# Graph kernel on one Trainium2 core: a chunked search before the first pass, and weight columns dealt to column groups in passes two to four

**Profile.** How to read it: one execution, slowest core, us unless ns; L and a number is a source line. 1 busy time by engine, 2 the same in 40 slices (tenths; PEclk the granted TensorE clock), 3 DMA queues, 4 the chain that set the end, 5 groups by cost and what they waited for, 6 DMA issues and landing times.

```text
span 12016.5 us, 159456 instructions
## 1 busy us (share of the span) xinstructions
PE 7819.2 (65%) x44902; PEld 5671.3 (47%) x44902; DVE 6687.7 (56%) x18838; ACT 1841.9 (15%) x1636; POOL 8160.1 (68%) x8452
## 2 busy tenths in 40 slices
PE   5999899899776666667666665766666500321325
PEld 3775565667554555545555544545555400321324
DVE  8996111221566666666666666766666601553557
ACT  5997000000011111111111111111111000000000
POOL 5452774667577777767777776777777567777771
PEclk8998999999788887878778787888788755665667
DMA  3442554889400000010000001000000021222221
GB/s 93 144 144 101 156 160 114 260 255 290 110 13 13 13 13 13 13 16 13 13 13 13 13 13 16 13 13 13 13 13 13 10 41 33 62 49 44 62 50 38
DMA packets 655610, 746.87 MB, mean 62 GB/s; under 512 B 265849, under 2 KB 395675, under 8 KB 655109
## 3 DMA queue, kind: packets, MB, share of 16 engines
q10 hardware_dynamic: 199808, 395.94, 10.2%
q0 software_dynamic: 267776, 156.25, 8.8%
q1 hardware_dynamic: 187654, 190.17, 5.2%
HBM read 566.06 MB, written 175.70 MB: 62 GB/s over the span
## 4 chain that ended last, share of the span: by engine, by line
POOL 52%; PE 18%; issue 17%; DVE 3%; DMA 0%; ACT 0%; SPq 0%; DVEq 0%; POOLq 0%; ACTq 0%
POOL work L832 52%; PE ps L999 13%; PE ps L933 1%; PE ps L1068 1%; PE ps L1151 1%; PE ps L1031 0%; PE ps L1162 0%; PE ps L1179 0%; PE ps L1046 0%; PE ps L1127 0%; DVE nodes L1643 0%; PE ps L1185 0%; PE ps L1177 0%; SPq L637 0%; DVE work L1563 0%
## 5 line engine op out<-in xcount | busy, mean ns | idle before, releaser
L832 POOL DMA_INDIRECT work<-tab_sp,nodes x4992 | 4726.7, 947 | 1724.3 <-issue 1520.6
L1046 PE MATMUL ps<-work 128*128 128x192 f32 x9984 | 2669.1, 411 | 1908.8 <-DVE work L1711 1869.8
L1046 PEld LDWEIGHTS ps<-work 128*128 128x128 f32 x9984 | 1990.8, 232 | 2484.8 <-issue 1464.0
L1938 DVE TENSOR_TENSOR work<-work,ps 128x192 f32 x4992 | 1744.2, 349 | 710.2 <-PE ps L1046 359.2
L832 POOL DMA_INDIRECT work<-tab_att,nodes x1664 | 1604.2, 964 | 627.0 <-issue 627.0
L1031 PE MATMUL ps<-work,wk 128*32 128x144 f32 x10080 | 1757.8, 327 | 2.3 <-DVE work L1938 2.3
L1711 DVE TENSOR_TENSOR work<-work,ps 128x512 f32<-128x512 f32 x1248 | 855.0, 685 | 1342.8 <-DMA work<-tab_sp,nodes 1312.4
L1363 ACT ACTIVATE work<-zero 128x2496 f32<-128x2496 f32 x318 | 725.4, 2282 | 5450.6 <-PE ps L1031 5445.2
L1031 PEld LDWEIGHTS ps<-work,wk 128*32 128x32 f32 x10080 | 1146.0, 124 | 556.8 <-issue 363.3
L1926 DVE TENSOR_TENSOR work<-work,ps 128x384 f32<-128x384 f32 x2496 | 1363.7, 547 | 0.0
L999 PE MATMUL ps<-nodes,work 128*96 128x400 fp8e4 (+1 forms) x6958 | 1249.4, 335 | 62.5 <-DVEq L1889 62.5
(11 more groups left out here) (276 smaller groups left out, 6299.5 us busy)
## 6 DMA issues: line engine op xcount, KB each, us to landing
nodes<-counts_d ACTq DMA_DIRECT2D x639, 550.0 KB, 4.7
counts_d<-nodes SPq DMA_DIRECT2D x50, 2475.0 KB, 8.4
work<-tab_sp,nodes POOLq DMA_INDIRECT x4992, 2.4
work<-edge_rows SPq DMA_DIRECT2D x112, 320.0 KB
edge_rows<-work ACTq DMA_DIRECT2D x104, 320.0 KB, 2.2
work<-tab_att,nodes POOLq DMA_INDIRECT x1664
work<-tab_gcn,nodes POOLq DMA_INDIRECT x704
work<-tab_h,idx POOLq DMA_INDIRECT x576
```

The source lines that it names most:

```text
L832: pool.indirect_dma_start(out=rows(p, r)[:, t, 0:ROW[p]], out_offset=None, in_=TABLE[p], in_offset=bass.IndirectOffsetOnAxis(ap=place, axi ...
L1046: last = nc.tensor.matmul(moment_place(t), u0[:, s % 2, t % SUB, :], vb[:, t % AHEAD, :, :].rearrange("p k j -> p (k j)"), start=True, sto ...
L1938: v.tensor_tensor(to, to, got, ALU.add).then_inc(mom_added.sem, 1)
```

**Old kernel.**

- median of 3 runs: 12021.71 us
- profiled execution, and its span: 12018.31 us, 12016.5 us
- set-up, gin1: 0 to 158, 158 to 1088 us
- gin2: 1241 to 2042 us
- gcn1, gcn2: 2147 to 2606, 2657 to 3116 us
- sp1, sp2, sp3: 3220 to 5257, 5360 to 7400, 7500 to 9540 us
- collect and apply: 9660 to 12016 us
- busy: PE, DVE, ACT, POOL: 65%, 56%, 15%, 68% of the span

**Reference program.**

```
# 1: two GIN layers              (passes "gin1", "gin2")
agg = segment_sum(x[src], dst);  h = relu((agg + x) @ W1 + b1) @ W2 + b2;  h = relu(h)
agg = segment_sum(h[src], dst);  out = relu((agg + h) @ W3 + b3) @ W4 + b4
# 2: twice a normalised sum      (passes "gcn1", "gcn2")
x = segment_sum(x[src] * dinv[src] * dinv[dst], dst)
# 3: three spline convolutions   (passes "sp1" to "sp3")
msg = sum over 8 corners of basis * (x @ W[kernel])[src];  agg = mean over dst;  x = leaky(bn(agg + x @ R + b))
# 4: attention with 4 heads      (passes "collect", "apply"), and the output
```

**Change tried.**

**Set-up in chunks.** The 16 columns are searched as four chunks of 4 (`EARLY`). Only chunk 0 is searched, coded, transposed and copied before gin1. Chunks 1 to 3 are fetched, coded (`code_step`, 8 instructions each) and transposed column by column (`turn_late`, `late_column`) inside gin1's turns (`LATE`). The split of x (`split_step`, 5 instructions) moves into gin1's first turn. Seven of the 14 comparisons of sources move to the very start.

**gin2.** `high_mid` is multiplied in two halves of 64 columns: the high part into PSUM partitions 0 to 63, the middle part into 64 to 127, and the low part alternates between them by block: three matmuls of 64 weight columns where there were one of 128 and one of 64. Near halves go from 36 to 32 and the destinations that go through counts from 8400 to 8800 (21 to 22 units).

**gcn1 and gcn2.** The three 32-column parts of each block become three matmuls, dealt in turn to PSUM partitions 0, 32, 64 and 96. The accumulator therefore has 128 rows where it had 96: GpSimd clears 32 more, the transposes are of 128 rows and L1643's reduction adds four parts where it added three.

**Last gathers.** Those of the three padding tiles are left out in all passes (`skipped`).

```diff
+EARLY = 4
-NEAR_HALVES = {"gin1": 24, "gin2": 36, "gcn1": 22, "gcn2": 22}
+NEAR_HALVES = {"gin1": 24, "gin2": 32, "gcn1": 22, "gcn2": 22}
-DENSE_NODES = {"gin1": 9800, "gin2": 8400, "gcn1": PAIRS * PN, "gcn2": PAIRS * PN}
+DENSE_NODES = {"gin1": 9800, "gin2": 8800, "gcn1": PAIRS * PN, "gcn2": PAIRS * PN}
+TILES = -(-E // P)
+LATE = {q: (4 * q - 3, 4 * q - 2) for q in (1, 2, 3)}
+def skipped(p, k, close):
+
+    return ET - TILES if close and k == near_halves(p) - 1 else 0
...
             hold(pool, "pool", firsts_known, 1)
+            rows_of_tiles(0, EARLY)
+            hold(pool, "pool", edges_known, 1)
+            edges_of_chunk(0)
+            hold(pool, "pool", firsts_known, 2)
+            rows_of_tiles(EARLY, KCOLS)
...
                             pool.memset(acc[C:2 * C, cols], 0.0)
-                            pool.memset(acc[2 * C:3 * C, cols], 0.0).then_inc(acc_clear, 1)
+                            pool.memset(acc[2 * C:3 * C, cols], 0.0)
+                            pool.memset(acc[3 * C:P, cols], 0.0).then_inc(acc_clear, 1)
...
-                    for t in range(G):
+                    last = skipped(p, k, close) if isinstance(k, int) else 0
+                    for t in range(G - last):
...
-            def piece_product(p, c, r, landed, sides, bank):
+            def piece_product_by_columns(c, r, landed, bank):
...
+                left, right = (ps[at_:at_ + HID, bank, 0:UN].rearrange("p (g n) -> p g n", g=UNIT) for at_ in (0, HID))
+                for t in range(c * HIS, min((c + 1) * HIS, NT)):
+                    got = piece(r)[:, :, (t - c * HIS) * PN:(t - c * HIS + 1) * PN]
+                    even = t % 2 == 0
+                    if not even:
+                        nc.tensor.matmul(right, low[:, t, :], got, start=False, stop=False)
+                    nc.tensor.matmul(left, high_mid[:, t, 0:HID], got, start=(t == 0), stop=(t == NT - 1))
+                    last = nc.tensor.matmul(right, high_mid[:, t, HID:P], got, start=(t == 0), stop=(t == NT - 1))
+                    if even:
+                        last = nc.tensor.matmul(left, low[:, t, :], got, start=False, stop=False)
...
+            def piece_product_by_quarters(c, r, landed, bank):
...
+                for t in range(c * HIS, min((c + 1) * HIS, NT)):
+                    got = piece(r)[:, :, (t - c * HIS) * PN:(t - c * HIS + 1) * PN]
+                    for q in range(3):
+                        n = 3 * t + q
+                        at_ = n % QT * C
+                        to = ps[at_:at_ + C, bank, 0:UN].rearrange("p (g n) -> p g n", g=UNIT)
+                        last = nc.tensor.matmul(to, parts3g[:, t, q * C:(q + 1) * C], got, start=(n < QT),
+                                                stop=(n >= 3 * NT - QT))
...
+                        for q in LATE:
+                            if turn == LATE[q][0] and b % 8 == 4 and b < 64:
+                                code_step(q, b // 8)
+                        for q, n in late_here(turn, b, 2):
+                            late_column(q, n)
                         if k is None:
+                            if b % 6 == 5 and b // 6 < 5:
+                                split_step(b // 6)
                             continue
```

More of the change, by code:

```diff
@@ L557, in subs_after, with late_places, late_here, late_before @@
             return [divmod(m, SUBS) for m in range(first, last)]
+        def late_places(q):
+            return [(LATE[q][1] + n // 6, n % 6 // 2, n % 2, n) for n in range(2 * EARLY)]
+        def late_here(turn, at_, each):
+            return [(q, n) for q in LATE for t, s, u, n in late_places(q)
+                    if t == turn and at_ == (10 * s + 7 + 2 * u if each == 1 else 20 * s + 23 + 4 * u)]
+        def late_before(turn, f):
+            return sum((t, 10 * s + 7) < (turn, f) for q in LATE for t, s, u, n in late_places(q))
         def dense_blocks(e):
@@ L1005, in near_pass @@
                 ring = ring_of(p, True)
-                sides = [(high_mid, P), (low, HID)] if p == "gin2" else [(parts3g, 3 * C)]
                 pe.wait_ge(parts_ready, LINEAR.index(p) + 1)
@@ L1450, in _ @@
                 act.sem_inc(counts_out[h], 16)
-            for q in range(KCOLS // SUB):
-                for part, bank, n in ((code, q, 2 * q + 1), (src_lo, 4 + q, 2 * q + 2)):
-                    act.wait_ge(grid_turned_ps, n)
-                    nc.scalar.activation(part[:, q * SUB * P:(q + 1) * SUB * P], ps[:, bank, :], ACT.Copy).then_inc(grid_turned, 1)
+            for part, bank, n in ((code, 4, 1), (src_lo, 5, 2)):
+                act.wait_ge(grid_turned_ps, n)
+                nc.scalar.activation(part[:, 0:EARLY * P], ps[:, bank, :], ACT.Copy).then_inc(grid_turned, 1)
             def rest(close):
@@ L1873, in split_rows @@
             def split_rows(p):
-                if p == "gin1":
-                    high, mid, lo = (parts1[:, :, q:q + C] for q in (0, C + 1, 2 * C + 1))
-                    left, src = x_left, xn[:, :, :]
-                    link(v.memset(parts1[:, :, C:C + 1], 1.0))
-                elif p == "gin2":
+                if p == "gin2":
                     dve.wait_ge(stored, 16 * PARTS)
@@ new lines, in _ @@
+            dve.wait_ge(pairs_in, 32)
+            for d in range(PAIR_RING - 1):
+                close_sources(d)
+            dve.wait_ge(consts, 7)
+            link(v.tensor_copy(ident_b[:, :], ident[:, :]))
+            link(v.tensor_copy(group_f[:, :], group_i[:, :]))
+            close_sources(PAIR_RING - 1)
+            dve.wait_ge(xload, 16 * 4)
+            count_tiles(0, EARLY)
+            last_tiles(0, EARLY)
+            count_tiles(EARLY, 10)
+            first_edges(0, EARLY)
+            count_tiles(10, KCOLS)
@@ L2191, in _ @@
+            last_tiles(EARLY, KCOLS)
+            for d in range(PAIR_RING, DIST):
+                close_sources(d)
             dve.wait_ge(consts, 8)
@@ L2219, in _ @@
             link(v.scalar_tensor_tensor(far[:, :], crowd[:, :], float(N), far[:, :], ALU.mult, ALU.max))
+            for step in range(8):
+                code_step(0, step)
+            first_edges(EARLY, KCOLS)
             dve.wait_ge(pairs_used, DIST)
```

220 lines of the change are left out of this document (138 added, 82 removed).

**Outcome.** The kernel now needs 1.7% less time.

The changed kernel takes 11817.84 us in the median of 4 runs (11816.44 to 11819.1), the kernel before 12021.7 us in runs on the same chip: ratio 0.983, 95% interval 0.9817 to 0.9844. The forecast was 11786 us with a range of 11740 to 11890. The profiled execution took 11816.44 us, 201.9 less than the profiled one of before.

| stretch | before | after | difference | forecast |
|---|---|---|---|---|
| start to first one-hot | 157.4 | 101.1 | -56.3 | -54 |
| gin1, to the copy of its counts out | 932.4 | 962.4 | **+30.0** | +9 |
| gin2, first product to last near sum | 800.2 | 650.4 | -149.8 | -151 |
| node work around gin2 | 257.7 | 257.9 | +0.2 | 0 |
| gcn1, first product to last addition | 460.2 | 446.7 | -13.5 | -16 |

The account below looks back on a forecast made before the run. GpSimd's gathers bound the spline passes, TensorE gin2 and gcn1, the scalar engine gin1, the vector engine set-up. Terms -54 + 9 - 151 - 16 - 11 + 3 - 15 = -235 from 12018.3 profiled: 11786 us on the runs' scale, range 11740 to 11890.

Parts of the forecast that it names:

- Set-up: Before gin1: earlier comparisons, no fetch waits, fewer codes and the split moved out save 54 us, range 44 to 62.
- gin1: Pass taking the work moved from set-up, on a vector engine with little slack: +9 us, between 4 and 25.
- The lead of 8 columns: In gin1, the vector engine's codes may run 8 columns ahead, covering 3.7 us of moved work.
- mostly eat slack: In gin1, the 24 copies out of PSUM, about 0.25 us each, were to cost mostly idle time.
- gin2: Products on two column groups overlap fully, 0.0833 us each, and GpSimd's gathers come last: -151 us.
- Rivals 1 to 3: Products in gin2, gcn1, gcn2: partial overlap, 11895 us, chance 0.13; weight loads exposed, 12615, 0.07; no overlap, 13928, 0.06.
- rival 3: Products in gin2, gcn1 and gcn2: no overlap, TensorE streams one matmul at a time, +1906 us, 13928; chance 0.06.
- gcn1: Four column groups at once, 0.0417 us a matmul; the pass ends on GpSimd's gathers, three fewer: -16 us.
- gcn2: Same 16 us gain, less 5 for a later start behind GpSimd's clears and a longer reduction: -11 us.
- The rest: Behind gcn2: sp1 delayed by the reduction, +3 us; three gathers fewer in sp1, sp2, sp3 and collect, -15.
- its cover is none: In sp1, sp2, sp3 and collect nothing hides GpSimd's last gathers, so leaving out three saves 3.75 us each.
- Rival 4: In gcn, faster requests load the DMA engines to 0.95 and stretch gathers: +27 us, 11814; inside the forecast's 0.72 chance.

Follow-up runs that it names:

- `copies_earlier`: Changed kernel with the late columns' copies 3 columns of one-hots earlier in the vector engine's order: 11812.0 us, ratio 0.9826 to the kernel before.
- `sorted_groups`: Changed kernel with the same matmuls sorted by column group within each piece in gin2, gcn1 and gcn2: 12531.0 us, ratio 1.0423 to the kernel before.
- `no_skip`: Changed kernel with the three gathers of padding done again at the end of each pass: 11846.8 us, ratio 0.9854 to the kernel before.

**Why the prediction came out as it did.**

The mechanism was right and the sum 32 us too good; two thirds of that is one term, gin1, and most of the rest is in what stands behind a last gather.

- **Set-up**, -54: it measured -56.3, by the steps given (first work at 9.10 us, both waits gone).
- **gin1**, "+9, between 4 and 25": +30.0. This is the term that was mis-sized, and it lies beyond its own range. The split was put at 4 us late ("11 - 3 - 3.7"); it cost 10.9, all of it, since neither cover was there. The "about 3" us of idle time in the first turn is a misreading: the trace of before has the vector engine busy 38.83 of that turn's 39.20 us (the row below). The lead of 8 columns, 3.7 us, was the size of a ring: in 32 samples of the changed kernel's trace, 30 us apart, the vector engine had begun 1 to 4 more columns than TensorE, never 8 (before: 1 to 5). The late codes and copies were put at about 5; they cost 19. Of that 10.9 stand in the turns with codes, 3.6 to 3.7 a chunk, the whole 4.4 less the 1 us a turn of slack, which was right (37.2 - 36.2). The other 8.6 stand in the turns with copies, which were to "mostly eat slack": 6 us of them were TensorE's waits for the place that each copy clears (`copies_earlier`), which the text priced at nothing ("TensorE's 24 transposes fit").

```profile
157.40:196.60 39.20, 31.06 (x182) 15.87 (x182) 38.83 (x177) 36.85 (x41) 30.48 (x29) 0.94 0.26 78
```

- **gin2**, -151: -149.8. Full overlap at 0.084 us a matmul, and GpSimd last: its last gather was put at 1872.9, less the 26 us by which the pass starts earlier; it stands at 1847.4. Its half is read 5.6 us later, for 4.6, when TensorE gets there without a wait, and the pass ends 12.7 us behind that, for 13. The rule of the Trainium skill, "TensorE: Matmul & The Clock Gate", Part 3, that weight loads overlap matmuls only across row groups, is not what the trace shows: 96 matmuls with 96 loads in 4.29 us, all with 128 rows. The 2.38 times that the same part of the Trainium skill gives for three column groups is passed by the 4.0 times of four groups here (0.167 / 0.042). Rivals 1 to 3 fall by these rows; `sorted_groups` shows what rival 3 would look like, and that even then seams overlap.
- **gcn1**, -16: -13.5. The last gather was put right (2574.5 less 175.9 is 2398.6; it starts at 2398.74), but its reader comes 7.8 us later and not 4.6. That row was from a spline pass, where the DMA engines have a share of 0.09; here they are at 0.89. That this share is the cause is argued and not shown: in the runs in which TensorE waited for that gather in gcn1 or gcn2, the time was anything from 5.4 to 7.8 us at about the same share.
- **gcn2**, -11: -7.9. It starts 5.1 us later behind gcn1's end, as put (+5); the clears, not the table, hold its first gather, as said. The pass itself is 13.0 us shorter for 16, but not by a long wait: the last half is read 5.8 us behind the start of its last gather, without one. That gather starts 1.3 us later in the pass than in gcn1, and the rest of the difference is in the tail.
- **The rest**, -12: -4.6. sp1 starts 3.3 us later, as put (+3). What failed is "its cover is none" for the last gathers. From its first gather to its last a spline pass is 5.4, 4.2 and 4.3 us shorter, more than the 3.75 asked; but to the last addition of its sums it is only 2.7, 1.7 and 1.9 shorter (6.3 for 11.25), and collect's gathers 2.9. Before, the last reader stood waiting 4.30 us for its gather and the work behind it took 10.16 us. Now it does not wait at all, and that work takes 13.0 to 13.2, with a granted clock of 0.91 for 1.00. The rows show it for sp3, before and then changed:

```profile
9554.10 0.29 DVE L1946 TENSOR_TENSOR big<-big,ps 32x144 f32 x1 [4.30 <-PE ps L1031]
9544.20:9554.40 10.20, 8.06 (x56) 6.28 (x56) 3.94 (x11) 2.28 (x1) 0.00 (x0) 1.00 0.00 0
```

```profile
9342.57 0.68 DVE L1797 TENSOR_TENSOR work<-work,ps 128x512 f32<-128x512 f32 x1
...
9355.44 0.29 DVE L2058 TENSOR_TENSOR big<-big,ps 32x144 f32 x1 [4.31 <-PE ps L1117]
9342.50:9355.80 13.30, 12.05 (x77) 8.96 (x75) 4.00 (x12) 2.28 (x1) 0.00 (x0) 0.91 0.00 0
```

  `no_skip` has the 4 us wait and the 10.2 us again, in all three passes; in the other runs, which skip, it is 11.2 (where the clock is 1.00) to 14.1 (where it is 0.85). So about 1 us is work of the group ahead that now lies behind the reader, and the rest went with the clock. Beside this, TensorE's 98 transposes behind the three passes took 8.73, 8.86 and 8.74 us where they took 8.59, 7.36 and 7.56. The 1 or 2 us that remain are less than the spread: in the profiled executions of ten kernels with the same code behind gcn2, that stretch ranged from 8892 to 8909 us.

Rival 4 (the DMA engines take gcn's gain) did not happen: the share stayed at 0.89, and GpSimd's gathers still start every 1.249 us.

What the forecast did not see is the balance it left in gin2: TensorE had 33 us of gaps there, and a 23rd unit was worth 27 us.

**What to carry to other kernels.**

Deal thin weight matmuls to different column groups in turn, neighbour by neighbour: order alone was worth 713 us here. Then look for what is last now, and shift work away from it once more. A ring's size is not a lead: count in the trace how far the producer really is ahead before crediting it as cover, and if two engines stand within 3% of each other, price moved work at its full length beyond the slack of each turn. Read the slack in the very stretch that is to absorb the work: the mean over gin1 was right and the first turn had none. And a wait of 4.3 us that 3.75 us of gathers are taken from can bring half of that, once the work ahead of it comes last.
